# Chunk 2's recurrence and chunk 3's tokens placed behind the first product of the feed-forward part

**Trace summary.** How to read it: one execution, slowest core, us unless ns; L and a number is a source line. 1 busy time by engine, 2 the same in 40 slices (tenths; PEclk the granted TensorE clock), 3 DMA queues, 4 the chain that set the end, 5 groups by cost and what they waited for, 6 DMA issues and landing times.

```text
span 416.2 us, 5935 instructions; the slowest of 8 cores (411.7 to 416.2 us)
## 1 busy us (share of the span) xinstructions
PE 313.5 (75%) x2262; PEld 255.9 (61%) x2262; DVE 268.8 (65%) x615; ACT 182.2 (44%) x316; POOL 92.3 (22%) x111
## 2 busy tenths in 40 slices
PE   0008598116967539795679999999999999999982
PEld 0006487014856427684458888888888788888861
DVE  2997599499899786997789688655244660021025
ACT  1650672676716272023559217482124354345322
POOL 5000000220000000000345203544131566435310
PEclk9999959556798968898899999999999999999996
DMA  7782108694300000000025301635122156433001
GB/s 184 206 270 106 30 26 257 226 324 154 101 1 3 0 4 3 1 3 0 7 96 143 85 27 31 173 101 153 50 64 89 50 146 187 149 107 121 0 0 50
DMA packets 11375, 38.80 MB, mean 93 GB/s; under 512 B 1360, under 2 KB 1872, under 8 KB 11344
## 3 DMA queue, kind: packets, MB, share of 16 engines
q0 software_dynamic: 6048, 22.02, 17.9%
q1 hardware_dynamic: 4864, 16.13, 12.3%
q10 hardware_dynamic: 432, 0.23, 0.4%
HBM read 37.33 MB, written 1.05 MB: 92 GB/s over the span
## 4 chain that ended last, share of the span: by engine, by line
PE 61%; DVE 23%; ACT 5%; DMA 5%; issue 4%; SPq 0%; DVEq 0%; ACTq 0%
PE wide L1669 43%; PE bank L1669 18%; DMA st<-w_ffn 4%; DVE tz L962 3%; DVE pw L961 2%; ACT st L471 2%; DMA EX<-a_re 1%; DVE kk L1298 1%; DVE pw L990 1%; DVE sw L1210 1%; DVE pw L991 1%; DVE zb L961 1%; DVE gt L1347 1%; DVE kk L1301 1%; DVE e L1219 1%
## 5 line engine op out<-in xcount | busy, mean ns | idle before, releaser
L416 POOL TENSOR_TENSOR G<-gt,G 128x512 fp32r<-128x512 f32 x32 | 42.4, 1324 | 154.9 <-DVE G L1352 136.5
L1669 PE MATMUL wide<-G,ring 128*128 128x512 f32 x256 | 61.8, 397 | 0.0
L1669 PE MATMUL wide<-H,ring 128*128 128x512 f32 x256 | 61.7, 397 | 0.0
L1669 PEld LDWEIGHTS wide<-H,ring 128*128 128x128 f32 x256 | 48.1, 188 | 10.1
L1669 PEld LDWEIGHTS wide<-G,ring 128*128 128x128 f32 x256 | 48.0, 188 | 10.2 <-DVE gt L1347 0.2
L1669 PE MATMUL wide<-hx,ring 128*128 128x512 f32 x128 | 34.4, 427 | 9.5 <-DVE gt L1347 5.2
L471 ACT ACTIVATE st<-st 128x1024 uint16<-128x1024 uint16 x22 | 29.0, 1339 | 28.3 <-DMA st<-w_ffn 28.3
L1669 PE MATMUL bank<-kk,wcs 128*128 128x256 f32 x128 | 33.0, 403 | 8.3 <-DVE kk L1301 8.3
L1669 PEld LDWEIGHTS wide<-hx,ring 128*128 128x128 f32 x128 | 25.7, 206 | 17.2 <-DVE gt L1347 6.5
L1669 PE MATMUL bank<-xn,wcs 128*128 128x256 f32 x128 | 31.9, 397 | 3.9 <-issue 3.9
L425 POOL DMA_DIRECT2D ring<-w_ffn x40 | 22.5, 567 | 53.8 <-PE wide L1669 53.4
(11 more groups left out here) (220 smaller groups left out, 541.5 us busy)
## 6 DMA issues: line engine op xcount, KB each, us to landing
ring<-w_ffn POOLq DMA_DIRECT2D x40, 512.0 KB, 3.8
st<-w_ffn SPq DMA_DIRECT2D x22, 512.0 KB, 5.9
wcs<-w_cs SPq DMA_DIRECT2D x1, 2048.0 KB, 12.5
W<-w_ffn POOLq DMA_DIRECT2D x2, 512.0 KB, 7.8
out<-hres SPq DMA_DIRECT2D x4, 256.0 KB, 2.0
W_tm<-w_tm SPq DMA_DIRECT2D x1, 768.0 KB, 9.2
cin<-c_in SPq DMA_DIRECT2D x1, 516.0 KB, 7.4
bm<-b_ri ACTq DMA_DIRECT2D x1, 129.0 KB, 4.0
```

What stands on the lines that cost most here:

```text
L416: eng.tensor_tensor(split_to(u, i, 1), gt[:, i % 2, 0:width(u)], split_to(u, i, 0), ALU.subtract).then_inc(*ffn_pool.step(f"l{i}"))
L1669: return eng.matmul(out_, w, x, start=start, stop=stop, **kws)
```

**Starting point.**

- time, median of 3 (range): 417.72 us (417.45 to 419.02)
- profiled execution, its own time: 418.18 us
- its span, slowest of 8 cores: 416.2 us (others 411.7 to 415.0)
- TensorE busy: 313.5 us, 75%
- VectorE busy: 268.8 us, 65%
- ScalarE busy: 182.2 us, 44%
- GpSimd busy: 92.3 us, 22%
- from 190 to 200 us: TensorE, VectorE, ScalarE busy: 5.48, 7.67, 5.49 us of 10
- from 200 to 220 us: the same: 14.97, 17.47, 9.54 us of 20
- from 220 to 240 us: the same: 20.00, 15.98, 10.98 us of 20
- from 240 to 260 us: the same: 20.00, 16.63, 9.40 us of 20

**Reference program.**

```python
# h: (32, 256 tokens, 256 channels), from a state-space kernel
h = 2 * einsum(C*B, exp(log(dA) * arange(L))).real          # "tokens"
h = layernorm(h + attn(h))
h = layernorm(h + ffn(h))

def attn(x):                                # RWKV block
    k, v, r = split(layernorm(x) @ W_tm)    # each mixed with the token before
    y = wkv(k, v)                           # log-sum-exp recurrence over tokens
    x = x + sigmoid(r) * y
    xn = layernorm(x)
    kk = (xn @ W_cm) * cmk + xp * (1 - cmk)
    return x + sigmoid(xn * cmr + xp * (1 - cmr)) * (square(relu(kk)) @ W_cp)

def ffn(h):                                 # ternary weights
    h = silu(h @ w1) * (h @ w2)             # 256 -> 1024
    h = gelu(h @ h1); h = gelu(h @ h2)      # 1024 -> 1024
    return h @ w3                           # 1024 -> 256
```

**Change tried.** Chunk 2's recurrence, until now begun in `mixed`, moves behind the `w` product of unit 0, as do the last steps of chunk 3's tables (`finished`, `low_weights`, `mid_weights`, the last `zb` products) and its tokens (`s4_tok(3, ...)`). Unit 0 gets a list of its own on each engine, `first_unit`; unit 1 keeps `stages`. Some PSUM banks move, and the tables of odd chunks are laid in SBUF where `H` will be, not `G`.

```diff
 def s4_bank(n, j):
-    return 2 if n < CH - 1 and j else 0
+    return S_CP if n == CH - 1 else 2 if j else 0
 def kvr_bank(n, j):
-    return (2, 3, S_ST)[j] if n < CH - 1 else KVR[j]
+    return ((2, 3, S_ST), (S_G, S_ST, S_A), KVR)[max(n - 1, 0)][j]

 # VectorE, opening
     b_relu(1, 0)
+    b_relu(1, 1)
+    products("pw", 3, 16)
+    b_relu(1, 2)
+    b_relu(1, 3)
+    b_xx(1, 1)
+    b_res(1, 1)
+    b_center3(1, 1)
     a_norm(2, 0)
-    products("pw", 3, 16)
-    finished("pw", 3)
-    b_relu(1, 1)
-    low_weights(3)
-    b_relu(1, 2)
-    a_mix(2, 1)
-    mid_weights(3)
-    b_relu(1, 3)
-    products("zb", 3, 16)
-    finished("zb", 3)
-    b_xx(1, 1)
-    a_mix(2, 2)
-    b_res(1, 1)
-    a_mix(2, 0)
-    b_center3(1, 1)
-    wkv_max(2, 0)
     b_newton3(1, 1)
     b_result(1, 1)
+    a_mix(2, 1)
+    a_mix(2, 2)
+    a_mix(2, 0)
+def first_unit():
+    finished("pw", 3);    gates(0)
+    low_weights(3);       gates(1, 2)
+    mid_weights(3);       gates(3, 4)
+    products("zb", 3, 16); gates(5)
+    finished("zb", 3);    gates(6)
+    wkv_max(2, 0);        gates(7)
     wkv_sum(2, 0)
     wkv_bb(2, 0)
+    a_sum(3)
     wkv_new(2, 0)
     wkv_aa(2, 0)
+    a_center(3, 1)
     wkv_gap(2, 0)
+    a_sum_sq(3)
+    wkv_out(2, 0); wkv_val(2, 0); wkv_res(2, 0)
+    a_norm(3, 1)
+    b_sum(2, 0); b_center(2, 0); b_sum_sq(2); b_norm(2, 0)
+    a_mix(3, 1); a_mix(3, 2); a_mix(3, 0)
+    b_relu(2, 0); wkv_max(3, 1); b_relu(2, 1); wkv_sum(3, 1)
...
 # ScalarE
+def first_unit():
+    a_x(3, 1); silu(0, 1, 2, 3, 4, 5, 6, 7)
+    tables(LN_EXP)
     a_decay(2, 0)
+    s4_x(3, 0)
+    a_log_sum(2, 0)
     s4_x(3, 1)
-    a_log_sum(2, 0)
     a_factors(2, 0)
-    tables(SILU)
+    a_sq(3, 1); a_rstd(3, 1)
+    tables(GELU)
+    a_tanh_r(2, 0); a_tanh_y(2, 0); gelu(1, 0, 1, 2)
+    b_sq(2, 0); b_prev(2, 0); a_prev(3, 1)
+    tables(LN_EXP)
+    b_rstd(2, 0)
+    tables(GELU)
+    gelu(1, 3, 4); b_tanh_r(2, 0); gelu(1, 5)
+    tables(LN_EXP)
+    a_exp(3, 1)
+    tables(GELU)
+    a_tanh_r(3, 1); a_tanh_y(3, 1); gelu(1, 6, 7)
...
 # TensorE, after mixed() (chunk 1's cm and cp, its mean3 and var3, chunk 2's k, v, r)
+def first_unit(lows):
+    w(0, 1, 2, 3, 4, 5, 6, 7)
+    for blocks in (range(FT - 1), [FT - 1]):
+        for m in range(2):
+            c_k(0, m, 0, lows, blocks)
     s4_tok(3, 0)
+    k(0, 1)
     s4_tok(3, 1)
+    k(1, 1)
+    a_mean(3, 1); k(2, 0); a_var(3, 1); k(2, 1)
+    k(3, 0, 1); k(4, 0, 1)
+    b_mean(2, 0); k(5, 0); b_var(2, 0); k(5, 1)
+    a_kvr(3, 1, 1); a_kvr(3, 1, 2); a_kvr(3, 1, 0)
+    b_cm(2, 0); k(6, 0); b_cm(2, 1); b_cp(2, 0); k(6, 1)
+    b_cm(2, 2); b_cp(2, 1); k(7, 0); b_cm(2, 3); b_cp(2, 2); k(7, 1)
+    b_cp(2, 3)
+    h(0, 0); h(1, 0); b_mean3(2, 0); h(0, 1); b_var3(2, 0)
+    b_mean(3, 1); h(1, 1); h(2, 0); b_var(3, 1); h(2, 1); h(3, 0, 1)
...
```

**Forecast.** TensorE was taken to bound the kernel from the gated layer's end onward, VectorE ahead of that. 13 us won, less 6.5, less about 6 of stalls, left little: 417 us, range 411 to 422.

**Effect.** Run time went up by 4.4%.

The changed kernel takes 436.44 us, median of 4 runs (435.57 to 437.75), against 418.37 us of the kernel before in the same comparison (417.45 to 419.08): ratio 1.0436, 95% interval 1.0397 to 1.0475, 4.4% slower. The profiled execution took 435.57 us, the span of its slowest core is 433.8 us.

What follows compares the result with a forecast made beforehand.

Steps and rivals of the forecast that it cites:

- the sum: Forecast's balance for unit 0's products: 13 us won, less 6.5 us, less about 6 us of stalls, leaving little.
- the way to slower: VectorE's operations stretched by GpSimd's work in crowded stages: chain grows another 4 us, TensorE stalls throughout, 421 us; slower 0.34.
- The input comes near 182 us, the first product starts near 184 us: Ahead of the gated layer: relu steps paced by products, first product near 184 instead of 193.39 us, about 10 us won.
- The last gate near 210 us: Gated layer: moved tables (about 9 us) and recurrence's maximum (3 us) between eight gates; still worth about 13 us.
- Chunk 3's two token products and four small statistics: Token products (2.2 us each) and statistics, about 6.5 us in all, stand where TensorE had no idle time.
- The chain of recurrence and second norms: Second product: 32 us of chain through ScalarE against 26 us of TensorE work, 6 us stalls; one more in third.

**Why the prediction was wrong.**

The prediction was 417 us, no change, in a range of 411 to 422; the changed kernel takes 436.44 against 418.37 us. The step that failed is the price of GpSimd's subtractions: the sum had nothing for them, the way to slower 4 us in one stage, and they cost 15.25 us over three. The main cause is that VectorE's moved work meets these subtractions. The change puts the end of chunk 3's tables and chunk 2's recurrence behind or between the eight gates of unit 0 (VectorE's multiplications in the gated first product; unit 0 is the first half of the feed-forward part), where GpSimd forms the low halves of the unit's results, 1.3 us each. A VectorE operation that begins while one runs, and reads all its data from SBUF, is held up until it is over; 17 operations were lengthened by 18.9 us in these stages. With the subtractions cut from 512 to 8 columns none is, and the slowest core of a die takes 418.25 us (median) instead of 434.1 (416.2 in the kernel before). With equally long, useless subtractions put behind the narrow ones, for whose results nobody waits, it takes 430.7 us, 12.5 of the 15.9 us more. The same cut in the kernel before gives 418.2 against 419.0 us. So about 15 to 16 us of the 18 hang on the subtractions, and about 12.5 of them are shown to be collisions by themselves.

The Trainium skill, page "SBUF — State Buffer", section "SBUF: two separate sides", says that GpSimd and a VectorE operation that runs in a two-port mode or has two inputs in SBUF share a pair of ports, which the one that starts first holds for its whole instruction while the other blocks. This trace agrees in the main: two scalings that take 0.41 us each without the subtractions take 1.40 and 3.71 us where they meet them, and a pair of operations with one operand in PSUM, 0.47 us each, began during a subtraction and kept its length. In one point the records differ from it, and the measurement decides: the second scaling began at 296.85 us, 0.47 us ahead of the next subtraction, and yet ended behind two of them.

Step by step:

- *The input comes near 182 us, the first product starts near 184 us.* They came at 183.35 and 185.13 us; before, the first product started at 193.39 us. The gain of the change is real, 8.3 us.
- *The last gate near 210 us, since VectorE carries tables and the recurrence's maximum between the gates.* The step was right that VectorE bounds this stage (28.16 of 29.48 us busy). Its operations were lengthened more than I allowed for: the last gate ended at 214.5 us, and at 206.0 us in the run with narrow subtractions. A 32-column operation took 1.48 instead of 0.29 us, the maximum's scan 2.35 instead of 1.27 us.
- *Chunk 3's two token products and four small statistics, 6.5 us, come onto a TensorE that never idled.* They are there, and the first token product took 3.42 us where 2.2 were assumed, in a stretch of granted clock 0.89 behind 2.27 us of idle time.
- *The chain of recurrence and second norms makes 6 us of stalls in the second product, one in the third.* TensorE was idle for 6.9 us in the second and 5.2 us in the third; with narrow subtractions it was 4.9 and 0.9 us. The largest, 4.24 us in the third, comes from two scalings of a second norm that a train of three subtractions holds up; without them it is gone, as is one of 4.08 us in the second, ahead of the statistics of chunk 2's second norm. One wait does not come from collisions: chunk 3's r product waits for chunk 2's norm, as the prediction had it, 0.8 us in the changed kernel and 2.5 us where the subtractions are narrow and TensorE gets there sooner. Not in the sum was TensorE's clock: behind the 4.08 us of idle time eight matmuls took 3.98 us instead of 2.19, and the granted clock was 0.82 in the stretch from 243.6 to 258.5 us.
- *Slower if GpSimd stretches VectorE's operations: the chain grows by another 4 us, 421 us.* The mechanism was right and the term mis-sized: 15.25 us over the three stages instead of 4. In the second product, where the chain stands, it was 2.72 us; the 6.61 us between the gates and the 5.92 us in the third product had been put at nothing.

The trace of the kernel before already had rows of this kind, an operation of 0.69 us that took 1.59 and a pair of 0.73 us that took 3.33:

```profile
208.08 1.59 DVE L1256 SCALAR_TENSOR_TENSOR e<-rw,e 128x512 f32<-128x512 f32 x1
...
228.05 3.33 DVE L1284 TENSOR_SCALAR xn<-xn,prm 128x256 f32<-128x256 f32 x2
```

I read them as exceptions, but 14 operations are lengthened in those stages, by 12.6 us. They cost that kernel nearly nothing: from 219.9 us on TensorE is busy without a break and VectorE not on its path, and the gated layer before that is 26.51 us long with them and 26.32 without.

Without the collisions the balance came out about as forecast: the three stages took 138.54 us against 127.95 before, 10.6 us more, with a first product some 10 us earlier, and the slowest core of a die 418.25 against 416.2 us. In part that is terms that cancel: the last gate came 4 us earlier than forecast, and TensorE's work in the second product took 56.08 us, 6.35 more than before.

Putting either half of the change back shows where the rest sits. With the tables back ahead of the gates and the tokens among the tiles of the gated product the kernel took 428.46 us, with the recurrence alone back 441.16 us: the recurrence in front of the gates delays them (TensorE waits 11.62 us for the first) by more than its place in the second product costs, once the tables stay between the gates. Not tried was another order of the same steps that keeps VectorE's chain clear of GpSimd's subtractions. Why a waiting VectorE operation doesn't get in between two of them is open.

**What to carry to other kernels.**

Before work of VectorE is moved to a place where it sets the end, look at GpSimd's timeline there: in the kernel before, 12.6 us of lengthened operations cost 0.5 us, no more than the measurement is uncertain, and in the changed one 18.9 us cost 15 to 16. Compare the duration of each VectorE operation with the shortest of its form; the difference shows as busy time, so neither the busy share nor the idle columns reveal it. To price it, shrink GpSimd's operation, and then put back one of the same length that nobody waits for. Here operations that read one operand from PSUM could stand beside a subtraction without being lengthened.

**What the runs showed of the hardware.**

A VectorE operation could be held up not by one GpSimd operation but by two in a row: the second scaling began at 296.85 us, while GpSimd issued a DMA, and ended 3.71 us later, behind two subtractions (297.32 and 299.12 us, 1.27 us each) with another DMA issue of 0.57 us between them. I had reckoned with one subtraction, 1.3 us, at a time. With the subtractions 8 columns wide (0.2 us) and the same DMA issues in place, both scalings took 0.41 us.

Operations that read one operand from PSUM were not held up: two of 0.47 us, which read TensorE's result, ran from 260.82 to 261.68 us beside a subtraction that lasted from 260.45 to 261.72 us, and all seven of this kind in the three stages kept their length within 0.03 us.
